# Reordering the first transfers of a fused adaLN attention and sparse FFN kernel over two DMA queues

### What does this kernel compute?

```
mod = (silu(c) @ wmod).reshape(4, 6, 1, 256)          # sa, ca, ga, sb, cb, gb
h = layernorm(x) * (1 + ca) + sa
x = x + ga * attn(h)     # q,k = rope(silu(h@Wq)), rope(silu(h@Wk)); v = h@Wv; 16 heads
                         # causal linear attention, gate, layernorm, @Wo
h = layernorm(x) * (1 + cb) + sb
x = x + gb * ffn(h)      # gelu(h@patterns.T) mean over tokens, top 256 of 2048,
                         # gelu, top 128 of 1024, softmax, gelu, top 256 of 2048
```

### What was edited?

Four transfers change their place. The k = 0 half of wmod's first 512 columns is issued ahead of the first x tile on SP's queue. The k = 1 half goes to ACT's queue, between c and the constants. wk goes to ACT's queue, behind the constants. What stood behind them on SP's queue is issued earlier by the two that left. Semaphores and waits, sizes and all computation are as before.

```
@@ block.sync
+            sp.dma_start(wmod_sb[:, 0, 0:FREE], wmod_rows[:, 0, 0:FREE]).then_inc(wmod_in[0], 16)
             sp.dma_start(x_all[:, 0:1, :], x_rows[:, 0:1, :]).then_inc(x_first_in, 16)
-            for k in range(KT):
-                sp.dma_start(wmod_sb[:, k, 0:FREE], wmod_rows[:, k, 0:FREE]).then_inc(wmod_in[k], 16)
-            for i, w in enumerate((wq, wk)):
-                sp.dma_start(w_raw[:, :, i * E:(i + 1) * E], w.rearrange("(k p) n -> p k n", p=P)).then_inc(wqk_in[i], 16)
+            sp.dma_start(w_raw[:, :, 0:E], wq.rearrange("(k p) n -> p k n", p=P)).then_inc(wqk_in[0], 16)
             sp.dma_start(x_all[:, 1:2, :], x_rows[:, 1:2, :]).then_inc(x_in[0], 16)
@@ block.scalar
             act.dma_start(cT[:], c_t.rearrange("p (k b) -> p k b", b=B)).then_inc(c_in, 16)
+            act.dma_start(wmod_sb[:, 1, 0:FREE], wmod.rearrange("(k p) n -> p k n", p=P)[:, 1, 0:FREE]).then_inc(wmod_in[1], 16)
             act.dma_start(first_sb[:, 0:CONST], first_c[:, 0:CONST]).then_inc(const_in, 16)
+            act.dma_start(w_raw[:, :, E:QK], wk.rearrange("(k p) n -> p k n", p=P)).then_inc(wqk_in[1], 16)
             act.wait_ge(c_in, 16)
```

### What did one profiled run look like?

One profiled execution on the slowest core, in us unless ns is written; L12 is line 12 of the kernel. 1 busy time (PEld: TensorE's weight loads), 2 busy tenths in 40 slices (PEclk: granted clock), 3 DMA queues, 4 the chain that ended last, 5 costly groups with the idle time before them and its releaser, 6 DMA issues.

```text
span 171.7 us, 4385 instructions; the slowest of 8 cores (169.4 to 171.7 us)
## 1 busy us (share of the span) xinstructions
PE 158.9 (93%) x1630; PEld 115.7 (67%) x1638; DVE 110.8 (65%) x370; ACT 89.4 (52%) x252; POOL 45.6 (27%) x83
## 2 busy tenths in 40 slices
PE   6879999989999999999999999999998988969890
PEld 2146577969897989787888888888855434424560
DVE  3267998989899998984251606602576758717732
ACT  3035855867887979696735565555441002800500
POOL 4135311817372827434316212000000000001000
PEclk9999999999999999999999999999999999987998
DMA  4999995030303031230000000002999303993004
GB/s 78 256 291 311 242 306 160 6 122 4 122 4 122 10 120 35 93 109 17 0 0 0 0 4 2 0 0 49 235 275 391 157 4 96 310 333 122 0 4 122
DMA packets 10884, 19.37 MB, mean 113 GB/s; under 512 B 1088, under 2 KB 7920, under 8 KB 10480
## 3 DMA queue, kind: packets, MB, share of 16 engines
q1 hardware_dynamic: 10576, 19.03, 36.3%
q10 hardware_dynamic: 288, 0.07, 0.2%
HBM read 18.57 MB, written 0.52 MB: 111 GB/s over the span
## 4 chain that ended last, share of the span: by engine, by line
PE 73%; DVE 10%; DMA 9%; issue 2%; ACT 2%; POOL 1%; DVEq 0%; ACTq 0%; SPq 0%
PE ps_f L913 32%; PE ps_o L913 10%; PE ps_s L913 9%; PE ps_qk L913 7%; DMA wout_sb<-wout_t 6%; PE ps_v L913 5%; PE ps_t L988 4%; DMA first_sb<-first_c 3%; PE ps_t L913 3%; PE ps_f L988 2%; DVE high L1758 1%; DVE rope_s L1653 1%; DVE qk_rot L1511 1%; PE ps_v L1190 1%; DVE ps_qk L1673 1%
## 5 line engine op out<-in xcount | busy, mean ns | idle before, releaser
L742 ACT ACTIVATE ps_f<-ps_f 128x512 f32<-128x512 f32 x31 | 18.1, 583 | 20.9 <-PE ps_f L913 20.8
L913 PE MATMUL ps_f<-h_hi,pat_hi 128*128 128x512 f32 x62 | 24.6, 397 | 0.0
L913 PE MATMUL ps_f<-h_hi,pat_lo 128*128 128x512 f32 x62 | 24.2, 391 | 0.0
L913 PE MATMUL ps_f<-h_lo,pat_hi 128*128 128x512 f32 x62 | 24.2, 390 | 0.0
L623 POOL TENSOR_TENSOR rstd<-var_eps,nhalf 128x1 f32<-128x1 f32 x16 | 8.8, 549 | 26.8 <-DVE var_eps L1393 26.8
L715 POOL CAST digits_b<-digits 128x20 bf16<-128x20 int32 (+4 forms) x5 | 1.7, 337 | 50.4 <-DVE digits L1728 50.4
L913 PE MATMUL ps_t<-filler,ones_b 128*128 128x512 bf16 (+1 forms) x48 | 14.2, 371 | 0.5 <-issue 0.2
L913 PEld LDWEIGHTS ps_f<-h_hi,pat_lo 128*128 128x128 f32 x62 | 11.6, 188 | 2.5
L913 PEld LDWEIGHTS ps_f<-h_hi,pat_hi 128*128 128x128 f32 x62 | 11.6, 188 | 2.4
L913 PEld LDWEIGHTS ps_f<-h_lo,pat_hi 128*128 128x128 f32 x62 | 11.7, 188 | 2.2
L1469 DVE TENSOR_TENSOR blocks<-ps_s,later_sb 128x512 f32<-128x512 f32 x16 | 10.2, 682 | 0.5 <-PE ps_s L913 0.5
(11 more groups left out here) (270 smaller groups left out, 387.3 us busy)
## 6 DMA issues: line engine op xcount, KB each, us to landing
wp_own<-wp_t SPq DMA_DIRECT2D x7, 512.0 KB, 3.5
wp_over<-wp_t SPq DMA_DIRECT2D x1, 2560.0 KB, 13.6
pat_raw<-pat_t SPq DMA_DIRECT2D x1, 2048.0 KB, 11.8
wp_over<-wp_t SPq DMA_DIRECT2D x1, 2048.0 KB, 18.5
outpat_sb<-outpat SPq DMA_DIRECT2D x1, 2048.0 KB, 16.1
wmod_sb<-wmod SPq DMA_DIRECT2D x1, 1024.0 KB, 9.8
wout_sb<-wout_t SPq DMA_DIRECT2D x1, 1024.0 KB, 11.1
wmod_sb<-wmod SPq DMA_DIRECT2D x2, 256.0 KB, 5.0
```

What stands on the lines that cost most here:

```text
L742: act.activation(group_bank(n)[:, :], group_bank(n)[:, :], ACT.Gelu, accum_out=acc[:, b, j, half:half + 1]).then_inc(gelu_done, 1)
L913: return pe.matmul(out_ap, lhsT, rhs, start=start, stop=stop, skip_group_check=True)
```

### How long did it take before?

| | us |
|---|---|
| median of 3 timed runs | 175.11 (173.06 to 175.5) |
| the profiled execution's own time | 173.58 |
| span of its slowest core (core 2) | 171.7 |
| spans of the 8 cores | 169.4 to 171.7 |
| PE busy | 158.9 (93%) |
| DVE busy | 110.8 (65%) |
| ACT busy | 89.4 (52%) |
| POOL busy | 45.6 (27%) |

### Faster or slower?

The changed kernel took 175.89 us (median of 22 runs, 175.34 to 176.83); the kernel before took 175.17 us (median of 22 runs). The time is that of the slowest core, and in most runs of before one or a few late cores set it: 15 of those 22 took more than 174.8 us, and so did 33 of 50 other runs of the same kernel whose cores are on record, most of them with one or two cores 2 to 5 us behind the median core at a mean granted clock of 0.97 to 0.98.

The account below looks back on a forecast made before the run. It took the start to be bound by the first transfers, not yet TensorE. A transpose delay of +0.7 us, less some tenths from earlier SP transfers, gave +0.5 us: 175.6 us, range 173.8 to 177.0 us.

Parts of the forecast that it names:

- the path: Kernel start: first transposes wait for the later of x and constants; modulation, first tile and pipeline follow; +0.7 us.
- the earlier second half: Modulation products: the 0.44 us wait for their second half is filled by a 0.54 us dummy matmul, so gain near nothing.
- the shift: First transposes about 0.7 us later; no other transfer in the chain's first 30 us could absorb it.
- the size of the two delays: First loads: constants landing at 6.3 to 6.8 us, first x tile 0.5 to 1.5 us later.
- the two landing times: Constants on ACT's queue at 6.3 to 6.8 us; x on SP's queue, its readiness put at 6.0 to 7.0 us.
- the start of the transposes: TensorE's first x tile: about 6.6 us, 0.7 us later than before.
- The sum: Constants on ACT's queue: 1.17 + 0.46 + 4.68 = 6.3 us at the earliest, up to 6.8 us behind 256 KB.
- Some tenths: Earlier transfers on SP's queue: a gain of some tenths of a us, taking +0.7 us to +0.5 us.

### Why was the prediction right in its path and wrong in its size?

**Main cause.** The start of this kernel needs 0.7 MB: two halves of the modulation, the first x tile and the constants with the identity. The change put 256 KB ahead of x on SP's queue and 256 KB ahead of the constants on ACT's, and the two queues together were no faster than the one: by 6 us the kernel had moved 0.75 MB, against 0.74 MB before. x and the constants only went to the back, and while they waited, wq and what follows it took their share. The first transposes started at 8.32 us in place of 5.73 (means over 8 cores), the mean span of the 8 cores rose from 170.8 to 172.9 us, and the ratio of the times is 1.0166.

That this is the cause is shown by undoing it. With x and the constants each ahead of their halves again the transposes started at 5.56 us, but the first `h_hi`, the first value that needs x and the modulation, still came at 11.21 us (9.72 before, 12.83 after the change) and the mean span was 171.9 us. With SP also kept from issuing wq before x had landed, the first `h_hi` came at 9.93 us and the mean span was 170.8 us, as before the change. That the queues share one rate is shown by the holding: with nothing else changed, keeping SP from issuing wq until x was there brought the constants on the other queue in at 5.7 to 7.1 us in place of 7.1 to 9.3. Whether the transfer engines or the memory behind them set that rate stays open: on core 2 of the kernel before, the engines' share was 0.94 between 3 and 4 us at 149 GB/s, and 1.06 between 7 and 8 us at 318 GB/s.

The Trainium skill, "DMA: Bandwidth & Descriptors", section "Rules for kernel authors", says that spreading transfers over several issuing engines doesn't help bandwidth, because they interleave on the same 16 engines. By that rule, the traces agree, with the 0.74 and 0.75 MB above.

**Right: the path.** The prediction said that the start is bound by x and the constants, that the transposes wait for the later of the two, that the earlier second half is worth close to nothing, and that the chain takes the shift on to the end. On the slowest cores the transposes moved by 3.17 us and the span by 3.0 us; on the mean of 8 cores of the profiled executions the first `h_hi` moved by 3.11 us and the span by 2.6. The third of these points holds for the slowest core, from which it was read; on three other cores of the kernel before TensorE stood still 0.44 to 0.86 us for that half.

**Wrong: the size of the two delays.** The predicted change was +0.5 us; the mean span gives +2.1 us and the ratio +2.9 us. That the predicted time of 175.6 us was near the measured 175.89 us is luck: the median of before is raised by runs with a late core, so that the medians differ by only 0.7 us, while the changed kernel slows every core. The steps that failed are the two landing times, and with them the start of the transposes:

- The constants were put at 6.3 to 6.8 us, from their old travel time of 4.7 us and from the 5.0 us of a 256 KB transfer of before. They landed at 7.1 to 9.3 us. The sum gave the transfers of the other queue no part in it: the 5.0 us were read from one queue that worked through its transfers in the order of need; on two queues the 66 KB shared the rate with x, wq and what follows. With SP held back they landed at 5.7 to 7.1 us behind the same 256 KB.
- x was to be 0.5 to 1.5 us later. It was 2.35 us later on average (3.35 to 5.70 us): it stands behind one half and beside the other. With the constants ahead of the second half it was still 1.27 us later.
- The transposes were put at 6.6 us, 0.7 us later than before, and started at 7.3 to 9.3 us, 2.59 us later on average.
- Some tenths were taken off for transfers that SP issues earlier. Behind the first `h_hi` the profiled execution was 0.5 us shorter than before; no run shows whether those transfers are the reason.

**Missed: TensorE's pace.** The prediction had no term for what a longer standstill does to TensorE. The dummies ended near 5 us and TensorE then stood still for 2.4 to 4.3 us. On most cores the work from the transposes to the first `h_hi` then took 4.6 us; with 18 dummies in place of 8 it took 3.3 us on every core, with the transposes as late as in the changed kernel, and the mean span fell from 172.9 to 171.7 us. So this pace costs the changed kernel 1.2 us. As a difference to the kernel before it is less, since two cores were at the slow pace there too and three waited for the second half: the way from the transposes to the first `h_hi` grew by 0.52 us on average (3.99 to 4.51), and by nothing on the slowest core (4.67 before, 4.64 after).

The Trainium skill, "TensorE: Matmul & The Clock Gate", section "Part 1: The HAM clock gate", has the array at 1.2 GHz when it has been idle and at 2.4 GHz when busy. The durations agree with two such levels: a dummy matmul of 512 columns was issued every 0.43 us at the start and about every 0.21 us behind the transposes of the fast cores.

**A rival that fell in part.** That the order inside a queue is all of it: with both orders put right on two queues the first `h_hi` still came at 11.21 us, 1.5 us late, because the second half landed at 8.1 to 8.9 us. The order inside a queue and what the other queue carries both count, as both decide what moves first.

### What carries over to other kernels?

A second queue moved no more bytes here than one that was already kept busy (0.75 and 0.74 MB by 6 us); it only changed what shared the rate. Put what is needed first at the head of the queues, and keep all that is needed later out of the other queue until it has landed. When the first real work of TensorE slips, let its dummy work slip with it: here that took the work that follows from 4.5 us to 3.3. When a metric takes the slowest of 8 cores, look at the mean of the cores too: a shift of 2.1 us in their mean showed as 0.7 us in the medians. Read a transfer's time from the rows of its own queue only as long as the other queue is quiet.

### What I had not expected of the hardware

- The slow pace doesn't always show in the granted clock. Core 0 of the changed kernel, its stretches (us, PE busy (x), PEclk, share of the transfer engines, GB/s), has a granted clock of 1.00 in each of its first 14 us, while the eight products of silu(c) with one half of the modulation took 0.60 us (0.40 us at the fast pace); core 4, at the same pace, shows 0.50:

```profile
9.00:10.00 1.00, 0.97 (x10) 1.00 0.85 236
10.00:11.00 1.00, 1.00 (x17) 1.00 0.95 279
```

```profile
9.00:10.00 1.00, 0.94 (x10) 0.50 1.02 330
10.00:11.00 1.00, 1.00 (x17) 0.50 1.05 296
```

  The dummies at the start, one every 0.43 us, have 1.00 beside them as well. So the pace of known instructions has to be read beside that column. Why the two cores differ in it stays open.
- A 1 KB transfer feels what is issued beside it: c, first on ACT's queue in both kernels, took 2.4 to 3.1 us from issue to landing before, and 3.0 to 4.1 us after. It goes with what SP's queue starts with: with the 128 KB of x first there again, and 256 KB still right behind c on its own queue, c took 2.5 to 3.2 us; with 256 KB first on SP's queue, and the 66 KB of the constants behind c, it took 3.1 to 3.8 us.
- One late core sets the time. In the 31 runs of before on record by core whose time was 174.8 to 177.2 us, the median core ended at 170.2 to 171.4 us, much as in the others, and the last one at 173.0 us and more, nearly always with a mean granted clock of 0.97 to 0.98. What takes the clock from it was not tried.
